# A routed feed-forward kernel: expert offsets summed on TensorE, two transfers and the shared products moved

## What was changed

- The expert's first slot is no longer scanned on VectorE from per-block totals. The totals are now one column per group with an expert on each partition; VectorE rounds them to tiles and multiplies them by a triangular table, and TensorE adds the result into the counts. The ends of the experts come from one more matmul. The slots are numbered group 1 first, then 0, and group 2 later.
- The expert product of w1's second part moves behind the counts; vw_ps is copied and stored in one piece and not in two halves.
- The clearing of group 1's table waits for the first part of w1 and not the third; the early half of w2 waits for the third and not the fourth. The clearing of group 2's table moves from GpSimd's queue, between scatters, to SyncE's behind w2.
- Three row tiles of group 0 get plain one-hots and one gets the distance table (two and two before), so there are seven one-hots and not six.
- Of the shared products, (0,2), (0,3) move from ahead of pair 0's second layer, and (1,0) to (1,3) from behind pairs 0 and 1, to behind pairs 2, 3 and 4. ReLU and square move along.

```diff
-CLEAR_AT = 8
+SH1_AT = {2: (0, 2), 3: (1, 0), 4: (1, 2)}
...
-        ntile_i = sb("ntile_i", [P, CT, E], I32)
-        scan = sb("scan", [P, 4, CT, 4 + E])
-        slot_e = sb("slot_e", [P, J, E])
+        ntile_i = sb("ntile_i", [E, GROUPS], I32)
+        base16 = sb("base16", [E, GROUPS, 2 * E], F16)
+        ends = sb("ends", [1, GROUPS, E])
...
-        away = [relus[:, :, :, :].bitcast(F16).rearrange("p r t d -> p (r t d)")[:, 0:NTA * P],
-                squares[:, 0:2, :, :].bitcast(F16).rearrange("p r t d -> p (r t d)")[:, 0:NTA * P]]
-        plain_j, both_j = tuple(range(NC // 2)), tuple(range(NC // 2, NC))
+        away = [relus[:, :, :, :].bitcast(F16).rearrange("p r t d -> p (r t d)")[:, 0:NTA * P]]
+        plain_j, both_j = tuple(range(NC - 1)), (NC - 1,)
...
-        totals_ps = z_ps[:, 3, 0:CT * E]
+        totals_ps = z_ps[0:E, 3, 0:GROUPS]
+        ends_ps = z_ps[0:1, 3, 64:64 + GROUPS * E]
...
-            def write_pieces(i, at_, width):
-                sp.dma_start(vw_dram[i, :, :, at_:at_ + width].rearrange("g k x -> (g k) x"),
-                             wp[:, i, at_:at_ + width]).then_inc(vw_written[i], 16)
+            def write_pieces(i):
+                sp.dma_start(vw_dram[i].rearrange("g k x -> (g k) x"), wp[:, i, :]).then_inc(vw_written[i], 16)
...
+            sp.wait_ge(vw_hi, 1)
+            write_pieces(0)
             sp.wait_ge(vw_mid, 1)
-            write_pieces(1, 0, VWR * H)
+            write_pieces(1)
             sp.wait_ge(vw_lo, 1)
-            write_pieces(2, 0, VWR * H)
+            write_pieces(2)
...
+            sp.wait_ge(xs_zero, 1)
+            sp.dma_start(sorted_dram[2].rearrange("(p t) k -> p t k", p=P), xs[:, G_TILES[1]:NX, :]).then_inc(cleared[2], 16)
...
             pool.wait_ge(xs_zero, 1)
+            pool.wait_ge(w1_loaded[0], 16)
+
+            pool.dma_start(sorted_dram[1].rearrange("(p t) k -> p t k", p=P), xs[:, 0:G_TILES[1], :]).then_inc(cleared[1], 16)
+            pool.wait_ge(decoded, WG)
             pool.wait_ge(w1_loaded[W1_PARTS - 2], 16)
-
-            def clear(g):
-                a = G_T0[g] - NTA
-                pool.dma_start(sorted_dram[g].rearrange("(p t) k -> p t k", p=P), xs[:, a:a + G_TILES[g], :]).then_inc(cleared[g], 16)
-
-            clear(1)
-            pool.wait_ge(decoded, WG)
-            pool.wait_ge(w1_loaded[W1_PARTS - 1], 16)
             for i in range(W2_EARLY):
                 part = slice(i * E // W2_PARTS, (i + 1) * E // W2_PARTS)
                 pool.dma_start(w2_in[:, part, :], w2[part].rearrange("e p x -> p e x")).then_inc(w2_early_loaded, 16)
             pool.wait_ge(t_hi2_copied, 1)
             pool.wait_ge(t_mid_copied, 1)
             pool.wait_ge(t_lo_ready, 1)
-            pool.wait_ge(slots_ready, 1)
             for g in range(1, GROUPS):
                 pool.wait_ge(cleared[g], 16)
-                for i, j in enumerate(G_J[g]):
-                    if g == 1 and 2 * i == CLEAR_AT:
-                        clear(2)
+                pool.wait_ge(slots_ready, g)
+                for j in G_J[g]:
...
             t_minus(0)
-            expert_vw(1)
             pe.wait_ge(small16_loaded, 16)
             pe.wait_ge(mask_ready, 1)
-            for b in range(CT):
-                js = G_J[BLOCK_GROUP[b]]
+            for g, js in enumerate(G_J):
                 for j in js:
-                    last = mm(totals_ps[:, b * E:(b + 1) * E], ones, mask16[:, j, :], start=(j == js[0]), stop=(j == js[-1]))
+                    last = mm(totals_ps[:, g:g + 1], mask16[:, j, :], ones[:, 0:1], start=(j == js[0]), stop=(j == js[-1]))
             last.then_inc(totals_done, 1)
-            pe.wait_ge(t_mid_copied, 1)
-            t_minus(1)
             pe.wait_ge(sigmoid_done, 1)
             cnt = route_ps[:, 0:J * E]
             mm(cnt, tri, mask16[:, :, :].rearrange("p j e -> p (j e)"), start=True, stop=False)
+            pe.wait_ge(t_mid_copied, 1)
+            t_minus(1)
             for g in range(GROUPS):
                 end = G_J[g][-1] + 1
                 for j in G_J[g][:-1]:
                     later = end - 1 - j
-                    last = mm(route_ps[:, (j + 1) * E:end * E].rearrange("p (j e) -> p j e", e=E), ones,
-                              mask16[:, j:j + 1, :].to_broadcast([P, later, E]), start=False,
-                              stop=(g == GROUPS - 1 and later == 1))
+                    mm(route_ps[:, (j + 1) * E:end * E].rearrange("p (j e) -> p j e", e=E), ones,
+                       mask16[:, j:j + 1, :].to_broadcast([P, later, E]), start=False, stop=False)
+            pe.wait_ge(base_ready, 1)
+            for g, js in enumerate(G_J):
+                last = mm(route_ps[:, js[0] * E:(js[-1] + 1) * E].rearrange("p (j e) -> p j e", e=E), ones[0:E, :],
+                          base16[:, g:g + 1, 0:E].to_broadcast([E, len(js), E]), start=False, stop=(g == GROUPS - 1))
             last.then_inc(counts_done, 1)
-
-            pe.wait_ge(vw_hi, 1)
+            mm(ends_ps.rearrange("p (g e) -> p g e", e=E), ones[0:E, 0:1], base16[:, :, E:2 * E], start=True, stop=True)\
+                .then_inc(ends_done, 1)
+
+            expert_vw(1)
             expert_vw(2)
             expert_vw(3)
             pe.wait_ge(t_lo_ready, 1)
             pe.wait_ge(shared_w1_loaded, 16)
             shared_vw()
             pe.wait_ge(slots_ready, 1)
+            pe.wait_ge(picked_ready, 1)
             pe.wait_ge(shared_vw_copied, 1)
             shared_first(0, 0)
             shared_first(0, 1)
...
-            shared_first(0, 2)
-            shared_first(0, 3)
             pe.wait_ge(w2_early_loaded, 16 * W2_EARLY)
             pe.wait_ge(w2_loaded, 16 * (W2_PARTS - W2_EARLY))
             for n in range(NP):
...
                             shared_second(i)
                     first_layer(n + 2)
                 second_layer(n)
-                if n < 2:
-                    shared_first(1, 2 * n)
-                    shared_first(1, 2 * n + 1)
+                if n in SH1_AT:
+                    m, c = SH1_AT[n]
+                    shared_first(m, c)
+                    shared_first(m, c + 1)
...
-            copy_vw_hi(0)
             act.wait_ge(t_less, 2)
             copy(t16[:, :, 2, :], rows_lo_ps.rearrange("p (j k) -> p j k", k=LANE), ACT.Copy).then_inc(t_lo_ready, 1)
-            copy_vw_hi(1)
+            act.wait_ge(vw_done, W1_PARTS)
+            copy(wp[:, 0, :], vw_ps, ACT.Copy).then_inc(vw_hi, 1)
...
             dve.wait_ge(totals_done, 1)
-            step(ts(ntile_i[:, :, :], totals_ps.rearrange("p (b e) -> p b e", e=E), 1.0 / P,
-                    (P - 1) / P - (P - 1) / (2 * P), ALU.mult, ALU.add))
-            step(ts(scan[:, 0, :, 4:], ntile_i[:, :, :], float(P), None, ALU.mult))
-            for n, d in enumerate((1, 2, 4)):
-                step(tt(scan[:, n + 1, :, 4:], scan[:, n, :, 4:], scan[:, n, :, 4 - d:4 + E - d], ALU.add))
-            step(tt(scan[:, 1, :, 4:], scan[:, 3, :, 4:], scan[:, 0, :, 4:], ALU.subtract))
+            dve.wait_ge(consts_loaded, 16)
+            step(ts(ntile_i[:, :], totals_ps, 1.0 / P, (P - 1) / P - (P - 1) / (2 * P), ALU.mult, ALU.add))
+            tt(base16[:, :, :], col("expert_tri", E).unsqueeze(1).to_broadcast([E, GROUPS, 2 * E]),
+               ntile_i[:, :].unsqueeze(2).to_broadcast([E, GROUPS, 2 * E]), ALU.mult).then_inc(base_ready, 1)
+
+            def pick(js):
+                return tt(picked[:, :, js[0]:js[-1] + 1, :].rearrange("p c j e -> p c (j e)"),
+                          sel[:, :, js[0]:js[-1] + 1, :].rearrange("p c j e -> p c (j e)"),
+                          route_ps[:, js[0] * E:(js[-1] + 1) * E].unsqueeze(1).to_broadcast([P, 2, len(js) * E]), ALU.mult)
+
+            def number_slots(js):
+                with nc.allow_low_precision(reason="a slot number is a small whole number"):
+                    return red(slot_i[:, :, js[0]:js[-1] + 1], picked[:, :, js[0]:js[-1] + 1, :], X_AXIS, ALU.add)
+
             dve.wait_ge(counts_done, 1)
-            step(tt(slot_e[:, :, :].rearrange("p (b j) e -> p b j e", b=CT),
-                    scan[:, 1, :, 4:].unsqueeze(2).to_broadcast([P, CT, NC, E]),
-                    route_ps[:, 0:J * E].rearrange("p (b j e) -> p b j e", b=CT, e=E), ALU.add))
-            step(tt(picked[:, :, :, :].rearrange("p c j e -> p c (j e)"),
-                    sel[:, :, :, :].rearrange("p c j e -> p c (j e)"),
-                    slot_e[:, :, :].rearrange("p j e -> p (j e)").unsqueeze(1).to_broadcast([P, 2, J * E]), ALU.mult))
-            with nc.allow_low_precision(reason="a slot number is a small whole number"):
-                red(slot_i[:, :, :], picked[:, :, :, :], X_AXIS, ALU.add).then_inc(slots_ready, 1)
+            step(pick(G_J[1]))
+            number_slots(G_J[1]).then_inc(slots_ready, 1)
+            step(pick(G_J[0]))
             step(red(slot_f[:, :, :], picked[:, :, 0:NC, :], X_AXIS, ALU.add))
```

(64 more changed lines are left out.)

## What the kernel has to compute

```python
# x: 2 x 1024 rows of 256; cond: 2 x 128; 8 experts, 2 per row
U = (cond @ W_dec + b_dec).reshape(B, 257, 30)          # low rank: 30
param = einsum('bik,kj->bij', U, V)
c = einsum('bsd,bde->bse', x, param[:, :-1]) + param[:, -1:]   # conditioned rows
logits = einsum('btd,ed->bte', c, gate_w)
idx = top_k(logits + lb_bias, 2)
w = sigmoid(logits at idx);  w = w / (sum(w) + 1e-6)
hidden = square(relu(einsum('nd,ehd->neh', c, w1)))     # per expert, 256 wide
expert_out = einsum('neh,edh->ned', hidden, w2)
shared = square(relu(c @ cfc.T)) @ cproj.T
out = x + sum_e w_e * expert_out_e + shared
```

## Where the time went without the edit

| | us |
|---|---|
| median of 3 runs | 135.41 (134.17 to 136.84) |
| profiled execution | 133.59, its span 131.8 |
| PE busy | 110.9 (84%) |
| POOL busy | 61.0 (46%) |
| DVE busy, ACT busy | 62.5, 47.5 |
| mean granted TensorE clock | 0.933 |

### Profiler output for the unedited kernel

One profiled execution on the slowest core, in us unless ns is written; L12 is line 12 of the kernel. 1 busy time (PEld: TensorE's weight loads), 2 busy tenths in 40 slices (PEclk: granted clock), 3 DMA queues, 4 the chain that ended last, 5 costly groups with the idle time before them and its releaser, 6 DMA issues.

```text
span 131.8 us, 2569 instructions
## 1 busy us (share of the span) xinstructions
PE 110.9 (84%) x829; PEld 81.9 (62%) x830; DVE 62.5 (47%) x132; ACT 47.5 (36%) x81; POOL 61.0 (46%) x66
## 2 busy tenths in 40 slices
PE   0597788997866999999999999999999999999000
PEld 0133367663314466688888888888888888888000
DVE  2400123869871434585324242323344761599991
ACT  4000012326585516655545555555135543100000
POOL 8400000142788777787200578200067777767830
PEclk9999998699999559999999999999999999999855
DMA  2999999669698403479999998833317888866772
GB/s 62 361 384 417 418 399 418 241 246 332 208 247 308 180 24 109 125 182 200 244 279 343 340 381 264 252 104 134 105 40 201 279 259 269 266 182 195 198 226 90
DMA packets 25020, 31.33 MB, mean 238 GB/s; under 512 B 7664, under 2 KB 20336, under 8 KB 25008
## 3 DMA queue, kind: packets, MB, share of 16 engines
q1 hardware_dynamic: 14528, 16.55, 37.6%
q0 software_dynamic: 2816, 7.28, 19.1%
q10 hardware_dynamic: 7664, 7.34, 17.1%
HBM read 18.45 MB, written 11.47 MB: 227 GB/s over the span
## 4 chain that ended last, share of the span: by engine, by line
PE 45%; DMA 19%; POOL 16%; issue 7%; SPq 6%; DVE 3%; POOLq 1%; ACT 1%; DVEq 0%
PE y_ps L622 27%; POOL fin L406 16%; DMA x_cols<-xT_dram 10%; PE z_ps L606 5%; PE z_ps L609 4%; DMA w_minor<-vw_pieces 4%; SPq L300 3%; PE sh_ps L507 3%; DMA fin<-expert_rows,slot_i 2%; DMA vw_pieces<-vw_pieces_sb 2%; PE y_ps L498 2%; DMA expert_rows<-y_sb 2%; PE y_ps L479 1%; SPq L304 1%; POOLq L90 1%
## 5 line engine op out<-in xcount | busy, mean ns | idle before, releaser
L622 PE MATMUL y_ps<-wdec_region,squares 128*128 x212 | 52.9, 395 | 0.0
L406 POOL DMA_INDIRECT fin<-expert_rows,slot_i x32 | 30.7, 960 | 32.6 <-DMA expert_rows<-y_sb 23.0
L622 PEld LDWEIGHTS y_ps<-wdec_region,squares 128*128 128x128 f32 x212 | 39.4, 195 | 4.9 <-issue 0.2
L877 DVE SCALAR_TENSOR_TENSOR squares<-z_ps,relus 128x512 f32<-128x512 f32 (+1 forms) x27 | 18.4, 680 | 30.5 <-ACT relus L707 30.5
L395 POOL DMA_INDIRECT t_sorted<-t_pieces,slot_i x24 | 23.5, 979 | 10.8 <-issue 7.0
L714 ACT ACTIVATE y_sb<-y_ps 128x512 f32<-128x512 f32 (+1 forms) x27 | 15.9, 589 | 18.0 <-PE y_ps L622 18.0
L707 ACT ACTIVATE relus<-z_ps 128x512 f32<-128x512 f32 (+1 forms) x27 | 15.9, 590 | 16.6 <-ACT y_sb L714 10.0
L606 PE MATMUL z_ps<-xt,w_major 128*128 128x128 bf16 x106 | 16.3, 224 | 1.4 <-DMA w_minor<-vw_pieces 1.4
L609 PE MATMUL z_ps<-xt,w_minor 96*128 96x128 bf16 x106 | 16.3, 224 | 0.0
L434 PE MATMUL sh_ps<-wdec_region,mu_sb 128*32 128x257 f32 x120 | 9.6, 441 | 6.1 <-DVE mu_sb L753 4.7
L606 PEld LDWEIGHTS z_ps<-xt,w_major 128*128 x106 | 10.4, 98 | 5.9 <-issue 4.8
(11 more groups left out here) (102 smaller groups left out, 99.8 us busy)
## 6 DMA issues: line engine op xcount, KB each, us to landing
expert_rows<-y_sb ACTq DMA_DIRECT2D x25, 256.0 KB, 3.3
wdec_region<-wdec_dram SPq DMA_DIRECT2D x7, 514.0 KB, 7.3
x_cols<-xT_dram SPq DMA_DIRECT2D x4, 512.0 KB, 11.1
w_sb<-w_dram SPq DMA_DIRECT2D x4, 512.0 KB, 13.7
w_sb<-xrows_dram SPq DMA_DIRECT2D x8, 256.0 KB, 4.4
out_dram<-fin SPq DMA_DIRECT2D x16, 128.0 KB, 2.7
wdec_region<-w_dram POOLq DMA_DIRECT2D x2, 512.0 KB, 6.0
wdec_region<-w_dram SPq DMA_DIRECT2D x2, 512.0 KB, 6.1
```

The costliest lines, as they stand in the source:

```text
L406: nc.gpsimd.indirect_dma_start(out=fin[:, j, c, :], out_offset=None, in_=y_dram[g], in_offset=bass.IndirectOffsetOnAxis(ap=slot_i[:, c, j: ...
L622: last = mm(y_ps[:, n % 2, t * D:(t + 1) * D], squares[:, n % HRING, t, k * P:(k + 1) * P], w2_in[:, bass.ds(e, 1), k * D:(k + 1) * D].rea ...
L877: stt(squares[:, n % HRING, 0:count, :], z_ps[:, at_:at_ + count, 0:KD * P], 0.0, relus[:, n % 2, 0:count, :], ALU.max, ALU.mult).then_inc ...
```

## A guess before measuring

GpSimd's last gathers behind pair 18 were taken to set the end; 0.5 us gained at the start, 0.4 lost at the square and 0.5 gained from an earlier low clock made about 0.6 us: 134.8 us, range 132.5 to 136.2.

## On the chip

Run time went up by 2.5%.

| | before | after |
|---|---|---|
| median of the comparison, 4 runs each | 134.91 us (134.17 to 136.84) | 138.16 us (137.18 to 138.65) |
| ratio, 95% interval | | 1.025 (1.015 to 1.035) |
| span of the profiled execution | 131.8 us | 136.0 us |
| first gather of group 1 begins | 96.02 | 99.51 |
| mean granted TensorE clock | 0.933 | 0.941 |

The kernel became 2.5% slower; 134.8 us was forecast. Most kernels here have some longer, slow executions, which the ratios leave out and the medians do not, and the profiled executions with only the clearing put back (137.82 us, its median 136.22), with shared products and w1's part put back (136.71, median 134.35) and with filled gap and products put back (137.05, median 135.17) are of that kind, so for these three the times of runs count more than the times of stages.

What follows compares the result with a forecast made beforehand.

Steps and rivals of the forecast that it cites:

- The end is set by GpSimd's gathers, which start behind pair 18, the last of group 1: End of kernel: GpSimd's last 24 gathers start at 96.02, after pair 18's store; the change gains what it brings pair 18 forward.
- The shared products that leave the place ahead of pair 0: TensorE at the first pairs: moving 2.0 us of half-clock products brings nothing, or loses 0.4 us to an uncovered square.
- The subtraction comes 0.2 to 0.3 us earlier and w_minor at about 40.0: Chain through vw_ps to the first pair: subtraction, at 30.92 before, and w_minor, landing at 40.48 before, come earlier; 0.5 us gained.
- The low clock is a stretch of time: TensorE, about 42.3 to 49.1 us: work leaving the half-clock stretch only lets other work in at the same half speed.
- The 0.5 us that the sum gave for a low clock beginning earlier: TensorE's low clock at the first pairs may begin earlier, in the idle time: 0.5 us gained.
- A rival of the prediction: TensorE idles 2 us ahead of the first pair, not 1.4; low stretch grows 3 us, half lost: 136.4 us.
- The earlier slots, scatters and the seventh one-hot stay hidden: Dispatch: slots free about 1.5 us earlier, so the seventh one-hot's 1 us and the earlier scatters cost nothing.
- The clearing on SyncE's queue: Clearing is off the path, since GpSimd idles 23 us ahead of its gathers; no term in the sum.

## Looking back

### Why the prediction was wrong

The forecast was 134.8 us, no change; 138.16 us was measured against 134.91. The main cause is two moves on TensorE that each left it idle where something else had to be waited for, and neither the new offset arithmetic nor the transfers that were moved: with the early shared products and the product of w1's second part both put back, and all the rest of the change kept, the kernel took 134.35 us, 0.998 of the kernel before (0.993 to 1.003).

- **The end is set by GpSimd's gathers, which start behind pair 18, the last of group 1: right for the kernel before, half right for the changed one.** Group 1's gathers began 3.49 us later (99.51 for 96.02), and the span grew by 4.2. In the changed kernel the last group's gathers then waited 1.03 us for the last pair's store, which took 3.83 us and landed at 119.70, and began 3.77 us later than before (120.53 for 116.76).
- **The shared products that leave the place ahead of pair 0 cost a wait of about 0.4 us for a square, and net of everything nothing or 0.4 us: this is the step that failed.** The products that stood there took 2.0 us at half clock and also covered the arrival of the late half of w2, which landed at 43.5 us before and at 46.17 after. With them gone TensorE stood idle for 3.34 us, and in their new place they took 1.06 us, so that only 1.0 us came back. The chain of before did not show this transfer, as it was in time; the issue at 36.7 and its 6.8 us to landing were in the profile, and set against the end of the first layers at 42.8 they give a wait of 0.7 us at least. Moved alone in the kernel before, the products cost 1.3% (ratio 1.0134, 1.0028 to 1.024), with a wait of 2.65 us for w2 and the pairs themselves no slower. From the start of the first pair to group 1's gathers it took 55.3 us before and 58.1 after, 57.5 with the products moved alone in the kernel before, and 56.0 with the products alone put back in the changed kernel.
- **The subtraction comes 0.2 to 0.3 us earlier and w_minor at about 40.0, for 0.5 us gained: wrong.** Taking w1's second product out of the time in which VectorE still picks the experts left TensorE idle for 1.70 us. The granted clock then fell from 1.0 to 0.5 (2.4 to 1.2 GHz) at about 28.0 us and rose at 31.4, and w1's 24 products took 3.51 us there. With matmuls of no use in the gap they took 1.92 us at the full clock. So the subtraction came 1.2 us later, not earlier, the dispatch of group 0 on TensorE (its one-hot products, L570) began at 34.05 us and not 32.54, and the first pair at 41.38 and not 40.72; w2's late half, which is issued behind the pieces of w1, went out at 37.4 and not 36.7. With the shared products put back, the kernel took 1.0249 of the kernel before (1.0115 to 1.0383) with the gap open and 0.9989 (0.9932 to 1.0047) with it filled; the medians of all runs put this nearer together, 1.014 and 1.005. The page "TensorE: Matmul & The Clock Gate" of the Trainium skill says, in its section on what is actually happening, that the throttled clock is the default and activity releases it; the kernels with the open and the filled gap agree.
- **The low clock is a stretch of time: right, but its place was taken as given.** Its length between 20 and 53 us was the same in both kernels, 3.4 and 6.8 us, and the mean clock even rose, 0.933 to 0.941. The 0.5 us that the sum gave for a low clock beginning earlier did not come: the stretch of 6.8 us began at 45.0 us and not 42.3, partly in the idle time. The first stretch was not free before either. It lay at 21.8 to 25.2 us, on TensorE work of the chain of waits, and the totals (TensorE's sums of each expert's entries) began at 27.25; in two kernels with the same routing and no low clock there (only the shared products moved, only the clearing moved) they began at 26.15 and 26.16, and the dispatch at 31.42 and 31.43. So the profiled execution of the kernel before had lost about 1 us to it, and the changed kernel's dispatch is 2.6 us behind an execution without it. A rival of the prediction had the low clock grow by 3 us, for 136.4 us (134.8 and half of 3 make 136.3); what happened was a move, not growth.
- **The earlier slots, scatters and the seventh one-hot stay hidden: right.** The first slots were ready at about 28.4 us and not 30.6, but the dispatch stands on TensorE behind w1's products and two shared products, and began later all the same. That is where the shorter offset chain went, and with both moves undone nothing of it can be measured (0.998).
- **The clearing on SyncE's queue** was put at nothing, as being off the path. Alone in the kernel before it cost 0.5% (ratio 1.0046, 0.999 to 1.010), with w2's late half at 7.4 us and not 6.8. In the changed kernel, putting it back gave 1.0125 (0.983 to 1.042), which settles nothing. The page "DMA: Bandwidth & Descriptors" of the Trainium skill says under "Queues, rings and completion order" that each DMA engine takes the descriptors of one ring in order and changes between rings in turn. By that a clearing behind w2 in the same queue should hold it back little, and 7.4 us beside 6.8 is little; still, in all seven profiles with the clearing there w2's late half took 7.2 to 9.1 us, and in the three without 6.6 to 7.1. Six of the seven also have the earlier scatters, so how much of the 8.76 us of the changed kernel is the clearing's stays open.

How the 2.5% divide between the two moves stays open: the products alone cost 1.3% in the kernel before, w1's part with the products in place 2.5% (1.4% by the medians), with intervals of one per cent and more on either side, and together not more than 2.5%. Both act on the same wait, for w2: one takes its cover away, the other issues the transfer later. That cover is not certain in the old order: with both moves put back, one execution, of 136.71 us, had w2 landing at 47.1 us, and TensorE waited 2.63 us behind the products. Issuing the late half of w2 earlier, which would tell how much the wait alone costs, was not tried.

### What to carry to other kernels

Work on an engine that looks idle in the critical chain can be the cover of a transfer that is in time only because of it: before moving work, list every wait that stands behind it in the queue and the landing time of each, also of those that no view shows as a wait. On TensorE, moving a product out of a place where it fills the time until another engine is done can cost twice, once as idle time and once as low clock on what comes next; look at the granted clock where the moved work will run, and put such work into the gap rather than behind it. And compare stages between profiles only after looking where the low clock lay in each: here it went with a difference of about 1 us in the start of one stage, between kernels with the same code up to that point.

### What the runs showed of the hardware

In three profiles a gap of 1.70 us in TensorE's work, with the clock full before it, was followed by 3.4 us at half clock, beginning 0.5, 1.6 and 2.1 us after the work had started again; after gaps of 0.71 us (three profiles) and 0.18 us (one) at the same place the clock stayed full. A low stretch also came without such a gap, at 21.8 us in the kernel before, so a gap is not its only occasion. The late half of w2, 2 x 512 KB from one queue, took between 6.6 and 9.1 us to land, by what else was in flight: 6.8 in the kernel before, 7.4 with the clearing behind it, 8.76 in the changed kernel and 9.1 when it was issued 1.8 us earlier there.
